# Row sums of the last two groups moved to VectorE, four signs to ScalarE, and the first group transposed in two halves, in a graph attention layer on one core

## The chip, the cores and the metric

The kernel runs on one core of one Trainium2 chip. The metric is device time in microseconds: the median of three runs of the kernel before is 278.36 us (277.78 to 278.63). Engines are named as the profile does: PE is TensorE (its weight loads PEld), DVE is VectorE, ACT is ScalarE, POOL is GpSimd, SP is SyncE. A name with q is an engine's queue of control instructions.

## What is computed

One graph attention layer behind a layer norm, with x of 4096 x 128 and an adjacency matrix of 4096 x 4096 (int32, about 0.2% ones):

```
h    = relu(layernorm(x));  Wh = h @ W
e    = leaky_relu((Wh @ a1)[:, None] + (Wh @ a2)[None, :], 0.2)
att  = softmax(where(adj > 0, e, -9e15), axis=1)
out  = x + elu(att @ Wh)
```

The exponential of a leaky ReLU of a sum s1 + s2 is a product of a row factor and a column factor, with one pair of factors where s1 + s2 is positive and another where it is negative. So att @ Wh needs two products of 0/1 matrices (the edges with a positive, and with a negative sum) with scaled rows of Wh. A row without any edge takes the mean of Wh over all nodes.

## The kernel before

**Tiling.** The 4096 nodes are G = 8 groups of 4 x 128 (B = 4 slots of a group). A group's output has GH = 8 halves of 2048 neighbours, r = 0 to 7; each is 16 pairs of matmuls (sum_a at line 1080, sum_b at line 1084) of 128 x 258 columns. In the first group the halves come as FIRST_ORDER says: (slot 0, first half), (1, first), (0, second), (1, second), then slots 2 and 3 in order; of the third and fourth half a first quarter is done ahead (quarter_masks, masks_behind_quarter).

**Start-up.** DVE takes moments of x (row_moments, row_stats), ACT or PE make normalised rows, PE transposes them (turn_h for groups 0 and 1, turn_x for the others), ACT stores them with a ReLU (store_hT), PE projects them (project), DVE reads s1 and s2 (read_s12), ACT makes the factors (factors), DVE scales the projected rows into a ring of three buffers, prod (scale_rows), ACT and POOL split them in two float16 parts, Y (high; line 389). keep_busy on PE is filler: matmuls of ones that nobody reads. spread_s1(0) makes the row of s1 of group 0, which the signs read. sum_rows(g) adds group g's rows of Wh to p_mean with four float32 matmuls (line 1053), each recorded as two; eight such calls make the mean. Those of groups 0 to 5 run in the start-up, by the table SUMMED; those of groups 6 and 7 run behind the first and second half of the first group.

**Each half.** DVE runs code_edges (line 441: the adjacency tile, int32, to bytes V), mask_b (line 449) and mask_a (line 453); mask_a releases the half on PE. They need signs of s1 + s2 in T8, which ACT makes with one Sign instruction for each slot of 128 neighbours (line 871), and DVE makes four of them for each of the first two groups (first_signs, line 489). ACT scales PE's sums into partB (scale_sums, line 938), DVE adds the other part (add_sums, line 629).

**The end of the first group.** Its order on DVE is written out by hand behind sum_parts and the other helpers: masks(0, 4), then a wait for e_ready, mean_summed, the third half and partB, then meanS (line 744), add_sums(0, 0), s1T, mmT and mmD, code and masks of half 5, add_sums(0, 1), code and masks of half 6, choose_path (from line 608: compares which set flag), first_signs of the second group, code and masks of half 7, add_sums(0, 2), code_edges(1, 0) and step(1, 0). Here step is mask_b(1, 0), code_edges(1, 1), mask_a(1, 0). Then every engine loads flag into a register (DVE at line 769, PE at 1169) and branches; a loop over the groups 1 to 6 and the last group follow, in which each half on DVE is one step of the same form, with parts of the previous group's end between.

## Time and profile before

| | us |
|---|---|
| median of three runs | 278.36 |
| the profiled execution: its time | 278.56 |
| its span, first to last instruction | 276.9 |
| PE busy | 267.5 |
| DVE busy | 244.9 |
| ACT busy | 190.3 |
| POOL busy | 44.5 |
| chain that ended last: share of PE | 85% |
| chain that ended last: share of DVE | 8% |

The busy sums are of the whole span, and they hide that the kernel has three stages: a start-up until the first masked matmul at 38.15 us, the first group until 70.27 us, and the loop. A row of the timeline merges neighbouring instructions of one form: its duration is then from the first start to the last end, and a float32 matmul counts as two.

### The profile page before, as it was taken

To read this page: it belongs to the slowest core of one execution; us is meant where nothing else is said; L and a number is where in the kernel's file an instruction comes from. 1 tells how busy PE (TensorE), PEld (TensorE's weight loads), DVE (VectorE), ACT (ScalarE), POOL (GpSimd) and SP (SyncE) were. 2 spreads that over 40 slices of the span, in tenths; PEclk is the share of its full clock that TensorE was granted. 3 is DMA by queue.
4 is the path that set the end of the run, shared out by engine and by line. 5 is a ranking of instruction groups with operands and counts; after the bars stand their busy time and mean duration, and the time that the engine had idled before them with its cause. 6 is when DMAs were issued, how large, how long until landed. Compare 5 with 4: busy or idle time off the path is not lost.

```text
span 276.9 us, 6655 instructions
## 1 busy us (share of the span) xinstructions
PE 267.5 (97%) x2317; PEld 233.5 (84%) x2317; DVE 244.9 (88%) x498; ACT 190.3 (69%) x331; POOL 44.5 (16%) x68
## 2 busy tenths in 40 slices
PE   7999999999999999999999999999999999999991
PEld 6888988888788888888888888888888888888880
DVE  5799999799999989987999789978997899789973
ACT  2599998679999877777777777777777778001020
POOL 5289992030000100010001000100010000100000
PEclk9999999999999999999999999999999999999997
DMA  7999708079998896887788868888789868100100
GB/s 237 417 436 438 308 0 305 0 289 424 424 336 321 337 367 253 322 343 277 289 305 341 301 272 305 310 331 303 296 310 334 303 246 329 76 2 0 40 25 19
DMA packets 7525, 73.18 MB, mean 264 GB/s; under 512 B 902, under 2 KB 1556, under 8 KB 3028
## 3 DMA queue, kind: packets, MB, share of 16 engines
q1 hardware_dynamic: 6624, 69.47, 65.9%
q0 software_dynamic: 736, 3.42, 3.2%
q8 instruction: 10, 0.16, 0.2%
q10 hardware_dynamic: 148, 0.07, 0.1%
q14 instruction: 7, 0.06, 0.1%
HBM read 70.85 MB, written 2.11 MB: 263 GB/s over the span
## 4 chain that ended last, share of the span: by engine, by line
PE 85%; DVE 8%; ACT 3%; issue 2%; DVEq 0%; POOL 0%; ACTq 0%; POOLq 0%
PE PB L1084 19%; PE PA L1080 19%; PE PR L1084 19%; PE TP L1080 19%; DVE V L441 2%; PE PJ L1015 2%; PE PB L1053 2%; ACT T_mem L871 1%; DVE WhM L476 1%; PE PT L1064 1%; DVE BT L449 1%; PE PJ L1064 1%; DVE WhM L629 1%; PE TP L1044 1%; PE TP L1043 1%
## 5 line engine op out<-in xcount | busy, mean ns | idle before, releaser
L871 ACT ACTIVATE T_mem<-s1row,s (+1 forms) x244 | 153.7, 709 | 1.5 <-issue 1.0
L1080 PE MATMUL PA<-Y,V 128*128 128x258 f16 x512 | 115.4, 272 | 0.7 <-DVE V L453 0.7
L1084 PE MATMUL PB<-Y,BT 128*128 128x258 f16 x512 | 115.4, 273 | 0.0
L1080 PE MATMUL TP<-Y,V 128*128 128x258 f16 x512 | 113.7, 272 | 0.1
L1084 PE MATMUL PR<-Y,BT 128*128 128x258 f16 x512 | 113.6, 273 | 0.0
L441 DVE TENSOR_SCALAR V<-adj_sb 128x2048 uint8<-128x2048 int32 x64 | 78.8, 1231 | 14.2 <-PE PR L1084 9.6
L1080 PEld LDWEIGHTS PA<-Y,V 128*128 128x128 fp8e4 x512 | 50.1, 98 | 8.2 <-issue 0.9
L1080 PEld LDWEIGHTS TP<-Y,V 128*128 128x128 fp8e4 x512 | 50.1, 98 | 7.6 <-issue 0.4
L1084 PEld LDWEIGHTS PB<-Y,BT 128*128 128x128 fp8e4 x512 | 49.5, 97 | 7.5
L1084 PEld LDWEIGHTS PR<-Y,BT 128*128 128x128 fp8e4 x512 | 49.5, 97 | 7.5
L453 DVE TENSOR_TENSOR V<-V,BT 128x512 int32<-128x512 int32 x62 | 43.2, 696 | 0.2
L449 DVE TENSOR_TENSOR BT<-V,T_mem 128x512 int32<-128x512 int32 x62 | 42.8, 691 | 0.3 <-DVE V L441 0.2
L407 POOL DMA_DIRECT2D out<-scratch x7 | 7.6, 1092 | 192.2 <-DVE scratch L663 192.2
L938 ACT ACTIVATE WhM<-PB,E 128x258 f32<-128x258 f32 x16 | 7.6, 475 | 26.9 <-PE PB L1084 26.9
L938 ACT ACTIVATE WhM<-PR,E 128x258 f32<-128x258 f32 x16 | 7.6, 473 | 23.5 <-PE PR L1084 23.5
L389 POOL TENSOR_TENSOR Y<-WhM,Y 128x258 f16<-128x258 f32 x28 | 21.7, 805 | 0.0
L947 ACT ACTIVATE scratch<-scratch 128x128 f32<-128x128 f32 x4 | 1.2, 310 | 15.7 <-DVE scratch L685 15.7
L363 POOL TENSOR_TENSOR rstd<-rstd,minushalf 128x4 f32<-128x4 f32 x8 | 10.0, 1255 | 0.6
L420 DVE BATCH_NORM_STATS2 stats<-x_sb 128x6 f32<-128x128 f32 x32 | 6.9, 277 | 3.4 <-DMA x_sb<-in_x 3.4
L886 ACT ACTIVATE Y<-WhM 128x1032 f16<-128x1032 f32 x8 | 8.5, 1068 | 1.7 <-DVE WhM L476 1.6
L629 DVE SCALAR_TENSOR_TENSOR WhM<-TP,E,WhM 128x258 f32<-128x258 f32 x16 | 7.7, 480 | 2.2 <-PE TP L1080 1.7
L1044 PE MATMUL TP<-negident,mv 128*128 128x128 f32 x48 | 9.3, 275 | 0.0
(117 smaller groups left out, 193.0 us busy)
## 6 DMA issues: line engine op xcount, KB each, us to landing
adj_sb<-in_adjT SPq DMA_DIRECT2D x30, 2048.0 KB, 7.7
adj_sb<-in_adjT SPq DMA_DIRECT2D x4, 1024.0 KB, 9.8
x_sb<-in_x SPq DMA_DIRECT2D x8, 256.0 KB, 4.0
out<-scratch POOLq DMA_DIRECT2D x7, 256.0 KB, 3.2
s1row<-s_rows POOLq DMA_DIRECT2D x1, 1536.0 KB, 10.8
out<-scratch SPq DMA_DIRECT2D x4, 64.0 KB, 2.0
BT<-in_W ACTq DMA_DIRECT2D x1, 64.0 KB, 3.3
BT<-in_a ACTq DMA_DIRECT2D x2, 0.5 KB
```

The source lines that it names most:

```text
L363: pool.tensor_tensor(rstd[:, slots(w)], rstd[:, slots(w)], minushalf[:, slots(w)], ALU.pow).then_inc(rstd_ready, 1)
L389: pool.tensor_tensor(Y[:, g * B + b, :, C:2 * C], prod[:, g % RING, b], Y[:, g * B + b, :, 0:C], ALU.subtract).then_inc(y_ready, 1)
L441: dve.tensor_scalar(V[:, r % R, :], adj_sb[:, b, hf * HC:(hf + 1) * HC], 0.0, float(EDGE), ALU.is_gt, ALU.mult).then_inc(v_ready, 1)
L449: dve.tensor_tensor(half_words(BT, r), half_words(V, r), signs, ALU.bitwise_and).then_inc(bt_ready, 1)
L453: dve.tensor_tensor(half_words(V, r), half_words(V, r), half_words(BT, r), ALU.bitwise_xor).then_inc(at_ready, 1)
L629: dve.scalar_tensor_tensor(both[:, b, :], PA[b % 2][:, 0:2 * C], E[:, 0, bass.ds(w * B + b, 1)], partB[:, b, :], ALU.mult, ALU.add).then_i ...
L871: act.activation(T8[:, (w + 1) % 2, s, :], s1row[:, bass.ds(w * GC, GC)], ACT.Sign, bias=s12[:, s, 1:2]).then_inc(signs_ready, count)
L886: act.activation(y_half(g, 0), prod[:, g % RING], ACT.Copy).then_inc(high_ready, 1)
L938: act.activation(partB[:, b, :], PB[b % 2][:, 0:2 * C], ACT.Copy, scale=E[:, 1, bass.ds(w * B + b, 1)]).then_inc(partB_ready, 1)
L1044: t = nc.tensor.matmul(TP[:, b * P:(b + 1) * P], mv[:, s, 0:1].to_broadcast([P, P]), negident[:, :], start=False, stop=True)
L1080: return nc.tensor.matmul(PA[b % 2][:, 0:2 * C], fp8_slot(V, r, s % HS), Y[:, s, 0, :], start=s == 0, stop=s == S - 1)
L1084: return nc.tensor.matmul(PB[b % 2][:, 0:2 * C], fp8_slot(BT, r, s % HS), Y[:, s, 1, :], start=s == 0 and not beside, stop=s == S - 1)
```

## The change

Six edits, in the order of the diff:

- The buffers both, partB, num and hp lie elsewhere in WhM, so that ring slots 0 and 1 of prod stay whole until the end of the first group.
- The first group is turned in halves: normalise_first does slots 0 and 1, then the reduction to Wext, then slots 2 and 3; turn_first on PE transposes two slots into TP and two into PA0, store_first on ACT copies each half. The filler of two matmuls (four records) behind it is gone. The copy of warep for a2 comes ahead of the stores, that for a1 behind them.
- The order of the start-up: on PE turn_h(1) and spread_s1(0) come behind project(0) and the zero matmul and ahead of project(1); on ACT factors(0) ahead of store_hT(1), and the row of s1 ahead of high(0); on DVE row_moments(3) behind scale_rows(0). sum_rows(w - 2) runs in each step w from 2 to 7.
- The row sums of groups 6 and 7: no sum_rows, but on DVE two multiplications of 128 x 512 by invf behind masks(0, 4), three additions of 512, 256 and 128 columns behind add_sums(0, 1), on PE one matmul against ones behind half 6, and on DVE one instruction that adds it to meanS, behind code_edges(1, 1). The wait for mean_ready 2 follows it, ahead of the load of flag.
- first_signs of the second group is gone; ACT makes these four signs too, and its signs of the second group are cut 10, 2, 12 and 8 instead of 7, 2, 9 and 10.
- masks(1, 0) comes ahead of code_edges(1, 1).

```diff
--- before.py
+++ after.py
...
-        partB = WhM[:, 0:B * 2 * C].rearrange("p (s c) -> p s c", s=B)
-        both = WhM[:, B * 2 * C:2 * B * 2 * C].rearrange("p (s c) -> p s c", s=B)
-        num = WhM[:, 4 * B * C:5 * B * C].rearrange("p (s c) -> p s c", s=B)
-        hp = WhM[:, 5 * B * C:5 * B * C + B * D].rearrange("p (s d) -> p s d", s=B)
+        both = WhM[:, 4 * B * C:6 * B * C].rearrange("p (s c) -> p s c", s=B)
+        partB = WhM[:, 6 * B * C:8 * B * C].rearrange("p (s c) -> p s c", s=B)
+        num = WhM[:, 0:B * C].rearrange("p (s c) -> p s c", s=B)
+        hp = WhM[:, B * C:B * C + B * D].rearrange("p (s d) -> p s d", s=B)
         Y = sb("Y", [P, S, 2, 2 * C], f16)
...
         p_row = PA[0]
+
+        p_first = PA[0][:, GC // 2:GC]
...
         h_act_ready = sem("h_act_ready")
+        first_turned = sem("first_turned")
+        first_hT_ready = sem("first_hT_ready")
         h_transposed = sem("h_transposed")
...
         mean_summed = sem("mean_summed")
+        rows_step = sem("rows_step")
+        last_mean_summed = sem("last_mean_summed")
         mean_ready = sem("mean_ready")
...
+        def last_rows(k):
+
+            return prod[:, (G - 2 + k) % RING, :, 0, 0:D]
+
         def per_slot(a, n):
...
-            def normalise_first():
+            def normalise_first(slots):
                 dve.wait_ge(rstd_ready, 1)
-                for b in range(B):
+                for b in slots:
                     dve.tensor_scalar(h_sb[:, 0, b, :], x_sb[:, b, :], mv[:, b, 0:1], rstd[:, b:b + 1],
...
                 dve.tensor_tensor(wa_prod[:, a, :], W_sb[:, :], p_a[:, a, :], ALU.mult).then_inc(wa_step, 1)
-            normalise_first()
+            normalise_first((0, 1))
             dve.wait_ge(wa_step, 2)
             dve.tensor_reduce(Wext[:, D:D + 2], wa_prod, AX.X, ALU.add).then_inc(wa_step, 1)
+            normalise_first((2, 3))
             dve.wait_ge(ssq_done, 1)
...
             read_s12(0)
-            row_moments(3)
...
                 dve.reciprocal(invf[:, g, :], prod[:, g % RING, :, 0, D]).then_inc(inv_ready, 1)
+                if g == 0:
+                    row_moments(3)
...
-            def step(w, r, last, read=True):
+            def step(w, r, last):
                 mask_b(w, r)
...
-                if r in (0, 2) and read:
+                if r in (0, 2):
                     add_sums(w - 1, r // 2 + 2)
...
             masks(0, 4)
+
+            dve.wait_ge(y_ready, S)
+            for k in range(2):
+                dve.wait_ge(prod_ready, G - 1 + k)
+                dve.wait_ge(inv_ready, G - 1 + k)
+                dve.tensor_tensor(last_rows(k), last_rows(k), per_slot(invf[:, G - 2 + k, :], D), ALU.mult).then_inc(rows_step, 1)
             dve.wait_ge(e_ready, 1)
-            dve.wait_ge(mean_summed, G)
+            dve.wait_ge(mean_summed, G - 2)
             dve.wait_ge(half_summed, 1 + FIRST_ORDER.index((0, 1)))
...
             add_sums(0, 1)
+            dve.wait_ge(rows_step, 2)
+            dve.tensor_tensor(last_rows(0), last_rows(0), last_rows(1), ALU.add).then_inc(rows_step, 1)
+            for k, n in enumerate((2, 1)):
+                dve.wait_ge(rows_step, 3 + k)
+                dve.tensor_tensor(last_rows(0)[:, 0:n, :], last_rows(0)[:, 0:n, :], last_rows(0)[:, n:2 * n, :],
+                                  ALU.add).then_inc(rows_step, 1)
             code_edges(0, 6)
...
             choose_path()
-            dve.wait_ge(wh_done, G)
-            dve.wait_ge(row_done, ROWS)
-            first_signs(G - 1, 2, 1)
             code_edges(0, 7)
...
             code_edges(1, 0)
+            masks(1, 0)
+            code_edges(1, 1)
+            dve.wait_ge(last_mean_summed, 1)
             dve.wait_ge(mean_ready, 1)
-            dve.wait_ge(dve_signs, 2 * DVE_SIGNS + B)
-            step(1, 0, False, False)
+            dve.scalar_tensor_tensor(meanS[:, 0:D], PX[:, 0:D], 1.0 / N, meanS[:, 0:D], ALU.mult,
+                                     ALU.add).then_inc(mean_ready, 1)
+            dve.wait_ge(mean_ready, 2)
...
             act.wait_ge(wa_step, 3)
-            for a in (1, 0):
+            def repeat_wa(a):
                 act.activation(warep[:, a, :], ones[:, :], ACT.Copy,
                                scale=Wext[:, D + a:D + a + 1]).then_inc(warep_ready, 1)
+
+            def store_first():
+
+                act.wait_ge(first_turned, 1)
+                act.activation(hT[:, 0:B // 2, :], TP[:, 0:GC // 2].rearrange("p (s q) -> p s q", s=B // 2),
+                               ACT.Relu).then_inc(first_hT_ready, 1)
+                act.wait_ge(h_transposed, 1)
+                act.activation(hT[:, B // 2:B, :], p_first.rearrange("p (s q) -> p s q", s=B // 2),
+                               ACT.Relu).then_inc(hT_ready, 1)
...
-            store_hT(0)
+            repeat_wa(1)
+            store_first()
+            repeat_wa(0)
             normalise(1)
+            factors(0)
             store_hT(1)
-            factors(0)
+            act.wait_ge(row_done, 1)
+            act.activation(s1row[:, 0:GC], p_row, ACT.Copy).then_inc(row_stored[0], 1)
+            high(0)
             factors(1)
-            high(0)
             store_hT(2)
             high(1)
-            act.wait_ge(row_done, 1)
-            act.activation(s1row[:, 0:GC], p_row, ACT.Copy).then_inc(row_stored[0], 1)
             act.wait_ge(row_stored[0], 1)
...
             act.wait_ge(row_stored[1], 1)
-            signs(1, 0, 7)
+            signs(1, 0, 10)
             act.wait_ge(e_ready, 1)
             scale_sums(0, 0, True)
-            signs(1, 7, 9)
+            signs(1, 10, 12)
             scale_sums(0, 1, True)
-            signs(1, 9, 18)
+            signs(1, 12, 24)
             scale_sums(0, RT, True)
-
-            signs(1, 18, S - B - 1)
-            signs(1, S - B - 1, S - B, 1 + B)
+            signs(1, 24, S)
             act.wait_ge(rows_loaded, 16)
...
+            def turn_first():
+
+                pe.wait_ge(h_ready, B // 2)
+                for b in range(B // 2):
+                    t = nc.tensor.transpose(TP[:, b * P:(b + 1) * P], h_sb[:, 0, b, :], ident[:, :])
+                t.then_inc(first_turned, 1)
+                pe.wait_ge(h_ready, B)
+                for b in range(B // 2):
+                    t = nc.tensor.transpose(p_first[:, b * P:(b + 1) * P], h_sb[:, 0, B // 2 + b, :], ident[:, :])
+                t.then_inc(h_transposed, 1)
+
             def turn_h(w):
-                if w:
-                    pe.wait_ge(h_act_ready, w * B)
-                    pe.wait_ge(hT_ready, w)
-                else:
-                    pe.wait_ge(h_ready, B)
+                pe.wait_ge(h_act_ready, w * B)
+                pe.wait_ge(hT_ready, w)
+                pe.wait_ge(first_hT_ready, 1)
                 for b in range(B):
...
-            turn_h(0)
-            keep_busy(PJ[:, 0, :], 2)
-            pe.wait_ge(hT_ready, 1)
+            turn_first()
+            pe.wait_ge(first_hT_ready, 1)
             pe.wait_ge(warep_ready, 1)
...
             project(0)
-            turn_h(1)
...
             nc.tensor.matmul(PB0[:, :], zero.to_broadcast([1, P]), zero.to_broadcast([1, 512]), start=True, stop=False)
+            turn_h(1)
+            spread_s1(0)
             project(1)
...
-            SUMMED = {3: (0,), 4: (1,), 5: (2,), 6: (3, 4), 7: (5,)}
             for w in range(ROWS, G):
                 turn_x(w)
-                if w == ROWS:
-                    spread_s1(0)
-                for g in SUMMED.get(w, ()):
-                    sum_rows(g)
+                sum_rows(w - 2)
                 project(w)
...
                     t.then_inc(half_summed, 1)
-                    if first and r == 0:
-                        sum_rows(G - 2)
                     if first and r == 1:
...
                                 sum_b(rr, rr - 2, s)
-                        sum_rows(G - 1)
...
                         nc.tensor.matmul(PX[:, 0:2], ones[0:2, :], mmD[:, :], start=True, stop=True).then_inc(mm_spread, 1)
+                    if first and r == R + 2:
+                        pe.wait_ge(rows_step, 5)
+                        pe.wait_ge(mmB_ready, 1)
+                        nc.tensor.matmul(PX[:, 0:D], ones[:, :], last_rows(0)[:, 0, :], start=True,
+                                         stop=True).then_inc(last_mean_summed, 1)
                     if not ((first or last) and r + 1 == GH):
...
                 pe.wait_ge(half_summed, GH)
-                pe.wait_ge(mean_ready, 1)
+                pe.wait_ge(mean_ready, 2)
                 pe.sem_inc(g_enter, 1)
```

## Rows read from the trace of the kernel before

**Rows 1.** Busy time of each engine by stretch, instructions in brackets, clock, DMA.

```profile
20.00:25.00 5.00, 4.95 (x42) 4.76 (x42) 4.86 (x16) 4.96 (x9) 4.92 (x7) 1.00 0.99 419
...
150.00:200.00 50.00, 50.00 (x450) 43.52 (x448) 44.20 (x75) 38.42 (x65) 1.83 (x2) 1.00 0.80 298
```

**Rows 2.** Timeline of PE, start-up: start, us, engine, line, tiles, count, idle before.

```profile
7.36 1.06 PE L1034 MATMUL TP<-ident,scratch 128*128 128x128 f32 x4
...
8.21 1.06 PE L1015 MATMUL PJ<-ones 128*128 128x128 f32 x4
...
9.11 1.22 PE L1091 MATMUL PR<-T_mem,warep 128*128 128x256 f32 x2
...
10.12 1.24 PE L1064 MATMUL PT<-Wext,T_mem 128*128 128x130 f32 x8
...
11.20 0.60 PE L1034 MATMUL TP<-ident,scratch 128*128 128x128 f32 x4
...
15.27 1.02 PE L1075 MATMUL PA<-T_mem,warep 128*128 128x512 f32 x2
```

**Rows 3.** Timeline of ACT in the same stretch.

```profile
8.46 0.60 ACT L866 ACTIVATE T_mem<-TP 128x512 f32<-128x512 f32 x1 [0.22 <-PE TP L1034]
...
11.83 0.60 ACT L866 ACTIVATE T_mem<-TP 128x512 f32<-128x512 f32 x1 [1.25 <-PE TP L1034]
...
12.33 0.48 ACT L881 ACTIVATE WhM<-s,shift 128x4 f32<-128x4 f32 x2
```

**Rows 4.** Timeline of DVE in the same stretch.

```profile
10.36 0.42 DVE L550 TENSOR_REDUCE shift<-PR 128x1 f32<-128x256 f32 x1 [0.94 <-PE PR L1091]
...
11.40 0.17 DVE L459 COPY s<-PT 128x8 f32<-128x8 f32 x1 [0.36 <-PE PT L1064]
...
11.48 0.86 DVE L420 BATCH_NORM_STATS2 stats<-x_sb 128x6 f32<-128x128 f32 x4
...
12.84 1.23 DVE L476 TENSOR_TENSOR WhM<-PT,WhM 128x1024 f32<-128x1024 f32 x1 [0.49 <-ACT WhM L881]
...
14.89 1.22 DVE L476 TENSOR_TENSOR WhM<-PJ,WhM 128x1024 f32<-128x1024 f32 x1
```

**Rows 5.** Timeline of DVE from the first group to the second.

```profile
51.28 0.69 DVE L453 TENSOR_TENSOR V<-V,BT 128x512 int32<-128x512 int32 x1
...
53.54 0.29 DVE L744 TENSOR_SCALAR meanS<-PB 128x128 f32<-128x128 f32 x1 [1.57 <-ACT WhM L938]
...
61.47 1.68 DVE L489 TENSOR_SCALAR T_mem<-s1row,stats 128x512 int8<-128x512 f32 x4
...
65.04 0.69 DVE L453 TENSOR_TENSOR V<-V,BT 128x512 int32<-128x512 int32 x1
...
67.46 0.69 DVE L449 TENSOR_TENSOR BT<-V,T_mem 128x512 int32<-128x512 int32 x1 [0.20 <-DVE V L441]
...
68.07 1.22 DVE L441 TENSOR_SCALAR V<-adj_sb 128x2048 uint8<-128x2048 int32 x1
...
71.55 0.69 DVE L453 TENSOR_TENSOR V<-V,BT 128x512 int32<-128x512 int32 x1
...
77.79 0.69 DVE L635 TENSOR_TENSOR WhM<-WhM 128x516 f32<-128x516 f32 x1
```

**Rows 6.** Timeline of ACT in the first group.

```profile
46.28 4.38 ACT L871 ACTIVATE T_mem<-s1row,s 128x512 int8<-128x512 f32 x7
...
52.93 0.48 ACT L938 ACTIVATE WhM<-PB,E 128x258 f32<-128x258 f32 x1 [2.27 <-PE PB L1084]
```

**Rows 7.** Timeline of PE: a row sum, the eighth half's start, the second group's start.

```profile
49.77 1.05 PE L1053 MATMUL PB<-WhM,invf 128*128 128x128 f32 x8
...
65.88 0.27 PE L1080 MATMUL TP<-Y,V 128*128 128x258 f16 x1
...
70.27 0.27 PE L1080 MATMUL PA<-Y,V 128*128 128x258 f16 x1 [0.66 <-DVE V L453]
```

**Rows 8.** Line 769 on the DVE queue: duration ns min/median/max, first and last start.

```profile
L769 DVEq TENSOR_LOAD <-flag x1: 551/551/551, 68.2 to 68.2; - x1
```


## The prediction

> **What bounds the kernel now.** I read the table of stretches first. From 150 to 200 us PE is busy all the time and DVE 88% of it; a matmul takes 50.00 / 450 = 0.111 us there, a half of 32 so 3.56 us [rows 1]. The loop is bound by PE and the change leaves its body alone, so what counts is when it starts, and whether its first halves find their masks. The start-up looks otherwise: from 20 to 25 us PE, DVE, ACT and POOL are busy 4.95, 4.86, 4.96 and 4.92 us of 5 [rows 1]. There no engine alone sets the pace, and a gain at the front comes through only if all four get it.
>
> The first group is read in the timelines. On PE the second group's first matmul, at 70.27, follows 0.66 us of idle, and its releaser is a mask on DVE, not PE's own work [rows 7]. The reader is to see that the end of the first group is a chain on DVE: behind masks(0, 4) DVE stands idle 1.57 us for ACT's partB, starts meanS at 53.54, and from there to the eighth half's mask_a at 65.04 it hardly rests; PE starts that half at 65.88, 0.84 us behind the start of the mask [rows 5, 7]. I take these 0.84 us as the hand-over from mask_a's start to PE everywhere. In the loop the second group's second half needs mask_a at 71.55, so it could start at 72.39 and does, by PE's pace, at 70.27 + 3.56 = 73.83: a lead of 1.44 us [rows 5, 7]. That is the lead that the change eats into or not.
>
> **PE's work.** Two sum_rows of 0.9 us each (1.05 us recorded for eight, the last one's end overlapping) go, one float32 matmul of two passes, about 0.2 us, comes [rows 7]. That is 1.6 us off PE in the first group, but they don't count as such: PE then waits for DVE's masks from the sixth half on. The changed buffers add no instruction, and I cost them at nothing; the six sum_rows of the start-up change places, not number.
>
> **DVE in the first group.** The two multiplications of 512 columns go into the idle ahead of meanS. Nearest row: 516 columns of float32 took 0.69 us [rows 5]. The next instruction starts some 0.09 us ahead of such an end where it doesn't need the result (11.40 + 0.17 against 11.48 [rows 4]), so each costs 0.60. DVE is free at 51.28 + 0.69 - 0.08 = 51.89 and done with both at 53.09. PartB must be there too: ACT now makes ten signs ahead of it, seven took 4.38 us and three more take 3 x 0.61, which gives 52.49, and the copy takes 0.4 to 0.5 more, 52.94, DVE at 53.05 [rows 6]. So meanS starts at 53.09 instead of 53.54: 0.45 us gained. The cover is the idle; without it the 1.2 us would be the price.
>
> The three additions lie bare behind add_sums(0, 1). The first is the same 0.69; a 128-column instruction took 0.29 [rows 5], and the line between them gives 0.42 for 256 columns: 1.40 us. The bounds are 0.6 (three short instructions that overlap) and 2.1 (three times 0.69). The four first_signs that go took 1.68, 1.6 with the overlap [rows 5]. So the eighth half's mask_a starts at 65.04 - 0.45 + 1.40 - 1.60 = 64.39, and PE starts that half some 0.6 us earlier; the four signs on ACT cost it 4 x 0.61 = 2.4 us, which its idle of 2.27 us ahead of partB and what it has behind the sixth half cover [rows 6]. If that cover were short, mask_b(1, 1) would wait for it.
>
> **Masks ahead of a code.** mask_a(1, 0) no longer stands behind code_edges(1, 1) of 1.22 us, which started at 68.07 [rows 5]. By this PE could start the second group without any idle, 0.6 + 0.66 = 1.3 us earlier than now, and 1.4 with the rest of the gap; the load of flag on PE lies ahead of the end of the eighth half and hides. That is not the end of it.
>
> **The added wait.** Now DVE runs code_edges(1, 1), then the instruction that adds the last sums to meanS, and then its queue stands at the wait for mean_ready 2 until that has ended. Behind this wait are queued the load of flag, the branch, and mask_b(1, 1), for which PE's second half waits. In the kernel before, the load starts at 68.2, when mask_b of 67.46 has ended (67.46 + 0.69 = 68.15), and its 0.55 us and the register work run beneath code_edges and mask_a [rows 5, 8]. Now nothing covers them. I take 0.35 us for the addition (128 columns took 0.29 [rows 5], its operand comes through a chain), 0.05 for the hand-over and 1.3 from the load's start to mask_b: the load's 0.55 and about the same again for the register work and the branch; bounds 0.55 and 1.5. Sum 1.7 us. The Trainium skill, page Perfetto Trace Analysis, section Per-engine timelines, says that a sequencer is ready for its next instruction only when a control instruction's own wait and execution are over; the row with the load agrees: it started at 68.2 and not when the queue had reached it.
>
> So mask_a(1, 1): before it stood 71.55 - 53.54 = 18.01 us behind meanS [rows 5]. Now 53.09 + 18.01 + 1.40 - 1.60 + 1.70 = 72.60, and PE starts the second group's second half at 73.44 instead of 73.83. The gain of the first group is 0.39 us, and PE stands idle about 0.9 us between the first and second half of the second group: it reached the first half early in vain. From there DVE needs about 2.4 us for a half (two masks of 0.60 and a code of 1.14, each less the overlap [rows 5]) and PE 3.56, so it gets its lead back, and nothing later is late.
>
> **The start-up.** PE transposes two slots from 7.36 in half the 0.85 us, ACT takes them up 0.25 us later as at 8.46 and copies in about 0.4 instead of 0.5, so s2_spread's matmul starts at 8.45 instead of 9.11 [rows 2, 3]; project(0) then ends about 0.5 us earlier than 11.20, and DVE reads it at 10.9 instead of 11.40. The second copy and the reordered warep delay ACT's normalise(1) by some 0.15 us. What counts more is that factors(0) no longer stands behind store_hT(1): DVE reads at 11.40, ACT makes the factors only at 12.33, and scale_rows(0) starts at 12.84 after 0.49 us of idle [rows 3, 4]. Now it starts at about 10.9 + 0.2 + 0.5 = 11.6. The row moments of 0.8 us then follow it, where before they filled the wait [rows 4]; 11.6 + 1.2 + 0.8 = 13.6, and 0.8 for the small instructions ahead of scale_rows(1) give 14.4 to 14.5 instead of 14.89. PE's project(1) has spread_s1(0) of 0.9 us [rows 2] ahead of it and ends at 13.1, in time. I take 0.5 us, with bounds 0 (one of the four full engines keeps its time) and 1.0. The timeline names next to no idle of DVE from 14.89 to 51.89, so they come through to meanS. If ACT or POOL, as full as DVE [rows 1], did not follow, they would not.
>
> **The sum.** 0.39 + 0.5 = 0.9 us. Against the profiled execution: span 276.9 to 276.0, its time 278.56 to 277.67. The median lies 0.2 below that execution, so 277.5.
>
> **The rivals.**
> - The flag's load hides after all, so that PE keeps what it gained. For it: DVE's queue ran ahead of its engine before [rows 8]. Against: here the wait for mean_ready has the engine's own last result as its condition. Then 1.4 + 0.5 = 1.9 us, 276.5.
> - The start-up gives nothing, as one of the full engines sets it [rows 1]. Then 0.4 us, 278.0.
> - Slower: PE's clock. Four transposes at 7.36 take 0.85 us to the next row, four at 11.20 only 0.60 recorded with the last one's tail: a pass of 0.21 against 0.11 us, the lower of the two levels (1.2 GHz) against the higher (2.4 GHz) [rows 2]. Ahead of the rise PE had been busy without a break, and the four filler passes at 8.21 were part of that [rows 2]; they are gone, and PE now idles some 0.25 us ahead of s2_spread. If the rise then comes so late that project(0), turn_h(1), spread_s1(0) and project(1) (1.1 + 0.5 + 0.9 + 1.0 = 3.5 us) run at the lower level, they cost up to 3.5 us more; half of it, 1.7 us, gives 279.2, all of it 281. It decides from 0.9 us on. Against it: apart from the filler and this idle PE's work up to there is the same. By the Trainium skill, TensorE: Matmul & The Clock Gate, section What's actually happening, the throttled clock is the default and activity releases it; the rows agree that it rose only under work.
> - The additions and the load of flag at their upper bounds (0.7 + 0.2 us more) and no gain at the front: 0.5 us slower, 278.9; a small share.
>
> **How the numbers follow.** Forecast 60%, hidden load 15%, no gain at the front 13%, late clock or the upper bounds 12%. The forecast's own range is 276.8 to 278.2. A measurement of this kernel can tell 0.3%, 0.84 us, from no change, and the forecast's 0.9 lies on that edge: half of it counts as faster. So faster 0.3 + 0.15, same 0.28 + 0.12, slower 0.15 with the rest. The range reaches from the hidden load to some way into the slower cases: 276.2 to 278.8.
>
> **What would show it.** In the changed kernel: the first scale_rows at about 11.6 and the second at 14.4; meanS about 0.9 us earlier than 53.54; PE's eighth half about 1.1 us earlier than 65.88; the second group's first matmul 1.8 to 1.9 us earlier than 70.27 with no idle ahead; then an idle of about 0.9 us on PE ahead of the second half, whose releaser is mask_a, and on DVE an idle above 1 us ahead of mask_b(1, 1). No such idle on DVE makes the load's rival right; passes of 0.21 us behind 10.2 us the clock's; DVE idle in the start-up the third.

## The result, and the profile after

Over 20 runs the changed kernel takes 278.84 us (278.12 to 280.82), the kernel before 278.15 us (277.66 to 278.86, 20 runs): ratio 1.0025, 95% interval 1.0014 to 1.0037. It became 0.7 us slower, where 0.9 us less had been forecast. The profiled execution has a span of 277.6 us.

The timeline of DVE after answers to [rows 4, 5]; line 482 is the small multiplication that makes fr, 451 code_edges, 499 first_signs, 463 mask_a, 762 and 789 meanS, 641 add_sums, 459 mask_b:

```profile
6.17 0.49 DVE L542 TENSOR_TENSOR BT<-BT,PR 128x128 f32<-128x128 f32 x2 [0.33 <-DMA BT<-in_W]
...
11.94 1.23 DVE L486 TENSOR_TENSOR WhM<-PT,WhM 128x1024 f32<-128x1024 f32 x1 [0.56 <-ACT WhM L915]
...
14.94 1.22 DVE L486 TENSOR_TENSOR WhM<-PJ,WhM 128x1024 f32<-128x1024 f32 x1
...
17.60 0.17 DVE L472 TENSOR_TENSOR s<-PT,rstd 128x8 f32<-128x8 f32 x1
...
18.74 0.52 DVE L482 TENSOR_TENSOR fr<-WhM,rstd 128x8 f32<-128x8 f32 x1
...
20.52 1.67 DVE L451 TENSOR_SCALAR V<-adj_sb 128x2048 uint8<-128x2048 int32 x1
...
29.03 2.92 DVE L499 TENSOR_SCALAR T_mem<-s1row,stats 128x512 int8<-128x512 f32 x4
...
52.69 0.69 DVE L463 TENSOR_TENSOR V<-V,BT 128x512 int32<-128x512 int32 x1
...
54.50 0.28 DVE L762 TENSOR_SCALAR meanS<-PB 128x128 f32<-128x128 f32 x1
54.70 0.48 DVE L641 SCALAR_TENSOR_TENSOR WhM<-PA,E,WhM 128x258 f32<-128x258 f32 x1
...
65.70 0.69 DVE L463 TENSOR_TENSOR V<-V,BT 128x512 int32<-128x512 int32 x1
...
69.29 1.22 DVE L451 TENSOR_SCALAR V<-adj_sb 128x2048 uint8<-128x2048 int32 x1
...
70.43 0.28 DVE L789 SCALAR_TENSOR_TENSOR meanS<-PT,meanS 128x128 f32<-128x128 f32 x1
...
72.25 0.69 DVE L459 TENSOR_TENSOR BT<-V,T_mem 128x512 int32<-128x512 int32 x1 [1.53 <-ACT T_mem L905]
...
73.99 0.68 DVE L463 TENSOR_TENSOR V<-V,BT 128x512 int32<-128x512 int32 x1
```

The reader is to see two things. From the first meanS on it goes as forecast, only shifted: mask_a(0, 4) starts at 52.69 instead of 51.28, meanS 1.81 us behind it (forecast 53.09 - 51.28), the eighth half's mask_a at 65.70 (64.39 + 1.41 = 65.80), and the mask that PE waits for at 73.99 (72.60 + 1.41 = 74.01). Ahead of that, the start-up lost 1.41 us where 0.5 had been expected as a gain. Scale_rows(0) came 0.9 us earlier, scale_rows(1) at 14.94 against 14.89, and from there DVE lost: 0.52, 1.67 and 2.92 us stand for what the kernel before did in 0.13, 1.20 and 2.08. That is 1.70 us more, of which 1.36 are left from scale_rows(1) to mask_a(0, 4), as some instructions between got shorter. Its rows of the same lines (472, 441, 489), from the timeline of DVE before:

```profile
17.48 0.15 DVE L462 TENSOR_TENSOR s<-PT,rstd 128x8 f32<-128x8 f32 x1
...
18.61 0.13 DVE L472 TENSOR_TENSOR fr<-WhM,rstd 128x8 f32<-128x8 f32 x1
18.78 1.23 DVE L476 TENSOR_TENSOR WhM<-PT,fr 128x1024 f32<-128x1024 f32 x1
...
20.00 1.20 DVE L441 TENSOR_SCALAR V<-adj_sb 128x2048 uint8<-128x2048 int32 x1
...
26.39 0.64 DVE L472 TENSOR_TENSOR fr<-WhM,rstd 128x8 f32<-128x8 f32 x1
...
28.46 2.08 DVE L489 TENSOR_SCALAR T_mem<-s1row,stats 128x512 int8<-128x512 f32 x4
```

No engine is named as a releaser of this time: it stands in the durations. I call 0.13, 1.20 and 2.08 the short pattern, and 0.52, 1.67 and 2.92 the long one. PE after, the page's line numbers being 1107 for project and 1123 for sum_a:

```profile
9.08 1.20 PE L1133 MATMUL PR<-T_mem,warep 128*128 128x256 f32 x2
...
10.09 1.08 PE L1107 MATMUL PT<-Wext,T_mem 128*128 128x130 f32 x8
...
55.28 0.27 PE L1123 MATMUL PA<-Y,V 128*128 128x258 f16 x1 [1.03 <-issue]
...
74.82 0.27 PE L1123 MATMUL PA<-Y,V 128*128 128x258 f16 x1 [0.80 <-DVE V L463]
```

The last row is the idle that the held flag load makes, 0.80 us ahead of the second group's second half (forecast 0.9), in the place of the 0.66 us ahead of its first [rows 7]. The load itself now starts when meanS has ended (70.43 + 0.28 = 70.71), and not at 68.2 [rows 8]:

```profile
L794 DVEq TENSOR_LOAD <-flag x1: 557/557/557, 70.8 to 70.8; - x1
```

### The profile page after: what moved, and what is told of

Its sections match the earlier page's. It is cut to its first block, busy times and chain, and to the rows that moved or that the text cites. A ratio compares the mean times of both kernels' runs of the same rounds, so it can differ in the third digit from the quotient of the medians.

```text
span 277.6 us, 6626 instructions
## 1 busy us (share of the span) xinstructions
PE 265.6 (96%) x2299; PEld 231.0 (83%) x2299; DVE 247.5 (89%) x500; ACT 192.9 (69%) x336; POOL 44.3 (16%) x68
## 4 chain that ended last, share of the span: by engine, by line
PE 75%; DVE 13%; issue 5%; ACT 4%; DMA 2%; DVEq 1%; ACTq 0%
PE PR L1127 18%; PE TP L1123 18%; PE PB L1127 17%; PE PA L1123 17%; DVE V L451 3%; DVE BT L459 2%; DMA BT<-in_W 2%; DVE T_mem L499 1%; ACT T_mem L905 1%; DVE V L463 1%; ACT Y L920 1%; DVE fr L482 1%; PE PT L1107 1%; DVE WhM L641 1%; ACT WhM L915 1%
## 5 line engine op out<-in xcount | busy, mean ns | idle before, releaser
L905 ACT ACTIVATE T_mem<-s1row,s (+1 forms) x248 | 156.3, 709 | 2.8 <-issue 2.4
L399 POOL TENSOR_TENSOR Y<-WhM,Y 128x258 f16<-128x258 f32 x28 | 23.3, 865 | 0.0
L1086 PE MATMUL TP<-ident,x_sb 128*128 128x128 f32 x48 | 9.3, 275 | 0.0
```

Of the source, the lines that this page charges most:

```text
L399: pool.tensor_tensor(Y[:, g * B + b, :, C:2 * C], prod[:, g % RING, b], Y[:, g * B + b, :, 0:C], ALU.subtract).then_inc(y_ready, 1)
L905: act.activation(T8[:, (w + 1) % 2, s, :], s1row[:, bass.ds(w * GC, GC)], ACT.Sign, bias=s12[:, s, 1:2]).then_inc(signs_ready, count)
L1086: nc.tensor.matmul(TP[:, b * P:(b + 1) * P], x_sb[:, s, :], ident[:, :], start=True, stop=False)
```

## The experiments

Each was timed in five rounds, the two with POOL cut in three, against the kernel before on the same chip. Times are medians, ratios those to that kernel before. The chips differ from one set of runs to another, and the kernel before takes 277.94 to 278.50 us in these sets, so between sets the ratios are the better measure.

**First group or start-up.** The first kernel has the hunks of the first group and of what is behind it (the buffers, last_rows, the row sums on VectorE, ACT's four signs, masks(1, 0) ahead of code_edges(1, 1)), with the old start-up; of its diff against the kernel before:

```diff
+            dve.wait_ge(mean_summed, G - 2)
...
+            masks(1, 0)
+            code_edges(1, 1)
+            dve.wait_ge(last_mean_summed, 1)
```

The second has the hunks of the start-up alone (the halves, the new order on PE, ACT and DVE, sum_rows(w - 2)):

```diff
-            normalise_first()
+            normalise_first((0, 1))
...
+            normalise_first((2, 3))
...
-            store_hT(0)
+            repeat_wa(1)
+            store_first()
+            repeat_wa(0)
             normalise(1)
-            store_hT(1)
             factors(0)
+            store_hT(1)
```

> The changes of the first group and behind it, with the start-up of the kernel before. My theory: the forecast's first-group part was right (0.39 us gained) and the whole miss lies in the start-up, so the time is 0.3 to 0.5 us below the kernel before, meanS starts at about 53.1 and PE's second half of the second group at about 73.4. Rival: the row sums on VectorE and the held load of the flag cost more than forecast; then it is as slow as the changed kernel, 0.5 to 0.8 us above the kernel before.

> The changes of the start-up (halves, order on PE, ACT and DVE, sum_rows by w - 2), with the first group of the kernel before. My theory: VectorE meets POOL's subtractions at other places between 15 and 35 us and its instructions there take longer; masks(0, 4) ends later than 51.9, by 0.7 to 1.4 us, and the time is 0.8 to 1.3 us above the kernel before. Rival: the start-up gives what was forecast and the late W load of the one profile hid it; then 0.3 to 0.5 us below the kernel before.

The first group alone: 277.71 us, 0.9986 (0.9976 to 0.9997), 0.40 us below the kernel before (278.11), where the forecast's part for the first group was 0.39. The start-up alone: 279.41 us, 1.0046 (1.0031 to 1.0060), 1.30 us above it. The sum, 0.9 us, is what the change as a whole costs, 0.7, within the intervals. The whole miss lies in the start-up.

**The held load of the flag.** The wait moves to where meanS is first read, into sum_parts and into the other side of the branch: in e3_all_flag_free in the changed kernel, in e4_first_group_flag_free in e1_first_group_only.

```diff
                                      ALU.add).then_inc(mean_ready, 1)
-            dve.wait_ge(mean_ready, 2)
...
                 dve.wait_ge(end_step, e + 2)
+                dve.wait_ge(mean_ready, 2)
                 for b in range(B):
```

> The changed kernel with the wait for mean_ready 2 moved from ahead of the flag's load into sum_parts, where meanS is read first. My theory: the load and branch hide under code_edges(1, 1) and mask_a again, mask_b(1, 1) starts 1.5 us earlier, and PE no longer idles 0.8 us ahead of the second group's second half: 0.8 us below the changed kernel, near the kernel before. Rival: PE's wait has another cause (signs of ACT, a tile); then nothing moves.

> The first-group changes alone, with the wait for mean_ready 2 moved as well. My theory: 0.39 + 0.8 to 0.9 us, so 1.2 us below the kernel before, with the second group's first matmul at about 68.9 and no idle behind it. Rival as for the run before: no more than the first-group changes alone give.

The changed kernel with the wait moved: 277.70 us, 0.9988 (0.9979 to 0.9997), against 1.0025 with the wait: 1.0 us. With the old start-up 276.64 us, 0.9949 (0.9936 to 0.9962), against 277.71: 1.07 us. DVE of the first of the two:

```profile
70.36 0.28 DVE L790 SCALAR_TENSOR_TENSOR meanS<-PT,meanS 128x128 f32<-128x128 f32 x1
...
70.78 0.69 DVE L459 TENSOR_TENSOR BT<-V,T_mem 128x512 int32<-128x512 int32 x1
...
72.53 0.68 DVE L463 TENSOR_TENSOR V<-V,BT 128x512 int32<-128x512 int32 x1
```

mask_b(1, 1) starts 0.42 us behind meanS instead of 1.82, and PE no longer waits there. The row of mask_b(1, 1) after names ACT's signs as the releaser of its 1.53 us of idle; that they go with the wait alone shows that it was the held load. It cost 1.0 us, as the forecast's first rival had it (1.9 against 0.9).

**Phase or work.** Is it the place where VectorE meets POOL (the phase) that costs, or the new order of the work? In e5_before_pad, one more small instruction on VectorE, behind the two that make e_bias and ahead of scale_rows(1), in the kernel before (the first hunk); in e6_factors_first, factors(1) ahead of high(0) in e3_all_flag_free (the second).

```diff
+                    for i in range(1):
+                        dve.tensor_scalar(pad[:, i:i + 1], shift[:, 0:1], 1.0, None, ALU.mult)
...
-            high(0)
             factors(1)
+            high(0)
```

> The kernel before with one more VectorE instruction of one column behind the two that make e_bias, so that scale_rows(1) starts some 0.1 us later against POOL. Theory of the phase: a shift of 0.1 us is enough to turn the meetings of VectorE and POOL over, so VectorE's small multiplication at 18.6 takes 0.5 instead of 0.13 us, code_edges behind it 1.66 instead of 1.20, first_signs 2.9 instead of 2.1, and the time rises by 1.0 to 1.3 us. Rival, that a change of order and not of phase costs: 0.1 us more and no longer instructions.

> The changed kernel with the unheld flag load and with factors(1) ahead of high(0) on ScalarE, so that scale_rows(1) does not wait for it and starts 0.1 us earlier. Theory of the phase: VectorE gets the short pattern of the kernel before back (0.13, 1.20 and 2.1 us), and the time falls by 1.3 us against the run with the unheld flag load alone, to about 276.5. Rival of the order: 0.1 us less at most.

Both left the time: 277.78 us, 1.0001 (0.9984 to 1.0018), and 277.69 us, 0.9992 (0.9983 to 1.0002), the same as 277.70. The rivals held, in this form. The table below shows why: neither moved the distance that counts.

**POOL's work cut.** Each of its 28 subtractions takes one column instead of 258, and two memsets clear the rest; the low parts of Y are left out of the sums. The edit is put on the kernel before (e7_before_short_pool) and on e2_startup_only (e8_startup_short_pool).

```diff
-                    pool.tensor_tensor(Y[:, g * B + b, :, C:2 * C], prod[:, g % RING, b], Y[:, g * B + b, :, 0:C],
+                    pool.tensor_tensor(Y[:, g * B + b, :, C:C + 1], prod[:, g % RING, b, :, 0:1], Y[:, g * B + b, :, 0:1],
...
+            dve.memset(Y[:, 0:14, :, C:2 * C], 0.0)
...
+                    pool.memset(Y[:, 14:28, :, C:2 * C], 0.0)
```

> The kernel before with POOL's 28 subtractions for Y cut to one column each; the rest of the low parts of Y is zero (memsets ahead of the start-up), so these parts of the sums are left out. It shows the start-up without most of POOL's work. If POOL slows VectorE there, code_edges and first_signs take their bare 1.2 and 1.7 us, masks(0, 4) ends 2 us or more earlier than 51.9, and the time falls by 1 us or more. If it does not, only the memsets show, within 1 us.

> The changed start-up with the first group of the kernel before, POOL cut in the same way (low parts of Y left out). Theory: without POOL's subtractions the changed start-up is the faster one, by 0.2 to 0.5 us against the run before this, where with them it was 1.3 us slower. Rival, that its order costs on PE or ScalarE: it stays 1 us or more slower than the run before this.

280.09 us (1.0073, 1.0058 to 1.0089) and 278.78 us (1.0022, 1.0008 to 1.0037). The expected fall of the first did not come: the memset on VectorE took 3.1 us at the front, scale_rows(0) started 1.7 us later (14.56 against 12.84), and PE's first masked matmul 1.36 us later (39.51 against 38.15). VectorE itself needed much less: from scale_rows(1) to mask_a(0, 4) it took 33.99 us, where with POOL's work it took 36.39, but then it stood idle 3.60 us for the partB that PE and ACT make. In e8_startup_short_pool this stretch took 34.14 us, against 37.72 with POOL's work. So POOL's work costs the old order 2.4 us and the changed one 3.6, and without it the two orders are almost equal on VectorE. Between the two kernels, which both have the memset, the changed start-up is now the faster one by the medians, 1.3 us, where with POOL's work it was 1.3 us slower; the spans of their profiled executions lie only 0.2 us apart (278.2 and 278.0), so the sign is shown and the size is not. Durations in the first, where the first code_edges also took 1.20 instead of 1.46:

```profile
21.67 1.20 DVE L443 TENSOR_SCALAR V<-adj_sb 128x2048 uint8<-128x2048 int32 x1
...
29.65 1.73 DVE L491 TENSOR_SCALAR T_mem<-s1row,stats 128x512 int8<-128x512 f32 x4
```

**The meeting itself.** POOL's first four subtractions, before:

```profile
15.82 3.48 POOL L389 TENSOR_TENSOR Y<-WhM,Y 128x258 f16<-128x258 f32 x4
...
20.52 3.06 POOL L389 TENSOR_TENSOR Y<-WhM,Y 128x258 f16<-128x258 f32 x4
```

and after:

```profile
15.75 3.48 POOL L399 TENSOR_TENSOR Y<-WhM,Y 128x258 f16<-128x258 f32 x4
...
20.45 3.49 POOL L399 TENSOR_TENSOR Y<-WhM,Y 128x258 f16<-128x258 f32 x4
```

Of the 28 before, one by one, with the shortest, the median and the longest duration in ns:

```profile
L389 POOL TENSOR_TENSOR Y<-WhM,Y x28: 647/656/1642, 15.8 to 42.6; 128x258 f16<-128x258 f32 x28
```

A subtraction takes 0.65 us; the second of the first four takes 1.64, beside code_edges(0, 0), which I read as POOL held up by VectorE. A VectorE instruction gets longer in its turn. What differs is how far behind the first subtraction (15.82 and 15.75) the multiplication of fr starts. I call this the distance: 18.61 - 15.82 = 2.79 us before, 18.74 - 15.75 = 2.99 after. The fourth subtraction by itself, before and then after, shows what it means:

```profile
18.65 0.66 POOL L389 TENSOR_TENSOR Y<-WhM,Y 128x258 f16<-128x258 f32 x1
```

```profile
18.58 0.65 POOL L399 TENSOR_TENSOR Y<-WhM,Y 128x258 f16<-128x258 f32 x1
```

Before, the multiplication starts at 18.61, ahead of this subtraction, and takes 0.13 us. After, it starts at 18.74, 0.16 us behind the subtraction's start, and ends at 19.26, 0.03 us behind the subtraction's end (18.58 + 0.65 = 19.23).

So I moved this distance by itself: three small instructions behind code_edges(0, 0) in the kernel before, some 0.2 us (e10_before_pad_code, the first hunk); then one, range(1) for range(3) (e14_before_pad_one); and one small POOL instruction, in e3_all_flag_free (e17_all_pool_pad) and in the changed kernel itself (e18_after_pool_pad; the second hunk).

```diff
                 if g in (1, 2, 3):
                     code_edges(0, g - 1)
+                if g == 1:
+                    for i in range(3):
+                        dve.tensor_scalar(pad[:, i:i + 1], shift[:, 0:1], 1.0, None, ALU.mult)
...
+            for i in range(1):
+                pool.tensor_tensor(pad[:, 0:4], minushalf[:, 0:4], minushalf[:, 4:8], ALU.add)
             for g in range(G - 1):
```

> The kernel before with three more VectorE instructions of one column behind code_edges(0, 0), some 0.2 us in all, so that the multiplication behind read_s12(2) starts 3.0 us behind POOL's first subtraction. Theory of the meeting: it takes 0.5 us, code_edges(0, 1) 1.66, first_signs 2.9, and the time rises by 1.0 to 1.4 us for 0.2 us of work. Rival, that the meeting is not what makes the pattern: at most 0.2 us more.

> The kernel before with one small VectorE instruction instead of three behind code_edges(0, 0), some 0.07 us. Theory of a meeting with a boundary: the multiplication starts 2.86 us behind POOL's first subtraction, short of the boundary between 2.8 and 3.0, and the time stays within 0.2 us of the kernel before; or just behind it, and all of the 1.45 us of the three comes at once. Rival, that lateness costs in proportion: 0.5 us more.

> The changed kernel with the unheld flag load (277.7 us), with one small POOL instruction of 0.28 us more ahead of its first subtraction. Theory of the meeting: POOL comes later, so VectorE's multiplication stands 2.7 us behind the first subtraction, takes 0.13 us, and the short pattern returns: more work and 1.0 to 1.4 us less time, 276.3 to 276.8. Rival: the pattern stays, and the time is 277.6 to 278.0.

> The changed kernel as it is, the flag's load still held, with one small POOL instruction more ahead of its first subtraction. Theory: the start-up's and the first group's gains both show, 0.4 + 0.4 us as forecast, and only the held load remains of the losses: 277.1 to 277.6, 0.5 to 0.9 us below the kernel before and 1.3 us below the changed kernel. Rival, that the held load and the long pattern cover each other: 276.2 to 276.8 or 278.5 and more.

Three small instructions: 279.56 us, 1.0052 (1.0040 to 1.0064), 1.45 us more for 0.2 us of work. DVE and POOL of that run:

```profile
17.22 0.26 DVE L566 TENSOR_SCALAR pad<-shift 128x1 f32<-128x1 f32 x3
...
18.54 0.53 DVE L473 TENSOR_TENSOR fr<-WhM,rstd 128x8 f32<-128x8 f32 x1
...
20.33 1.67 DVE L442 TENSOR_SCALAR V<-adj_sb 128x2048 uint8<-128x2048 int32 x1
...
28.84 2.91 DVE L490 TENSOR_SCALAR T_mem<-s1row,stats 128x512 int8<-128x512 f32 x4
...
52.49 0.69 DVE L454 TENSOR_TENSOR V<-V,BT 128x512 int32<-128x512 int32 x1
```

```profile
15.56 3.48 POOL L390 TENSOR_TENSOR Y<-WhM,Y 128x258 f16<-128x258 f32 x4
```

It is the changed kernel's long pattern in the old kernel: 18.54 - 15.56 = 2.98, then 0.53, 1.67, 2.91 us. One small instruction: 278.39 us, 1.0014 (1.0002 to 1.0026), 0.45 us more; its profiled execution has the short pattern at 2.85, and its twelve times run from 277.61 to 278.93, so whether it crosses in some executions stays open. The POOL instruction: 276.23 us, 0.9941 (0.9928 to 0.9954), 1.47 us less than without it by the medians and 1.3 by the ratios (0.9988 without), for more work:

```profile
18.06 0.13 DVE L485 TENSOR_TENSOR fr<-WhM,rstd 128x8 f32<-128x8 f32 x1
...
19.45 1.20 DVE L454 TENSOR_SCALAR V<-adj_sb 128x2048 uint8<-128x2048 int32 x1
...
27.90 2.09 DVE L502 TENSOR_SCALAR T_mem<-s1row,stats 128x512 int8<-128x512 f32 x4
...
50.71 0.69 DVE L466 TENSOR_TENSOR V<-V,BT 128x512 int32<-128x512 int32 x1
```

```profile
15.07 0.20 POOL L396 TENSOR_TENSOR pad<-minushalf 128x4 f32<-128x4 f32 x1
...
15.22 3.50 POOL L402 TENSOR_TENSOR Y<-WhM,Y 128x258 f16<-128x258 f32 x4
```

It is the fastest kernel of the study, 1.7 us below the kernel before. With the flag's load still held, e18_after_pool_pad: 277.49 us, 0.9968 (0.9958 to 0.9977). That is the changed kernel plus 0.2 us of POOL's work, and by the medians 1.35 us faster than the changed kernel, by the ratios 1.6 (0.9968 against 1.0025).

**Which edit of the start-up.** On the way I took the edits back, singly and in pairs. The hunks below are, in their order: the table of the sums instead of sum_rows(w - 2), put on e3_all_flag_free (e9_all_sums_as_before; e11_before_sums_early is the reverse, sum_rows(w - 2) in the kernel before); spread_s1(0) in its old place, with the copy of its row, on e9 (e12_all_old_spread; e13_startup_old_spread is the same start-up with the old first group); and the order of factors(0) and row_moments(3) alone, on e4_first_group_flag_free (e16_first_group_order). e15_first_group_halves is e4 with the halves alone.

```diff
+            SUMMED = {3: (0,), 4: (1,), 5: (2,), 6: (3, 4), 7: (5,)}
...
-                sum_rows(w - 2)
+                for g in SUMMED.get(w, ()):
+                    sum_rows(g)
...
-            spread_s1(0)
             project(1)
...
                 turn_x(w)
+                if w == ROWS:
+                    spread_s1(0)
...
             read_s12(0)
-            row_moments(3)
...
+                if g == 0:
+                    row_moments(3)
...
             normalise(1)
-            store_hT(1)
             factors(0)
+            store_hT(1)
```

> The changed kernel with the unheld flag load, and with sum_rows of the start-up back in the table of the kernel before (none in the step of group 2, two in that of group 6). Theory: sum_rows(0) ahead of project(2) ends that projection 0.2 us too late for VectorE, read_s12(2) waits, and the small multiplication behind it starts 3.0 instead of 2.8 us behind POOL's first subtraction and falls behind another of them; with the table back VectorE gets the short pattern (0.13, 1.20, 2.1 us), masks(0, 4) ends at 51.5 to 51.9, and the time falls by 1.0 to 1.4 us against the run with the unheld flag load alone, to 276.3 to 276.7. Rival, that the order on ScalarE or the halves cost: it stays within 0.3 us of 277.7.

> The kernel before with sum_rows(w - 2) in each step and nothing else of the change; spread_s1(0) stays in the step of group 2, so project(2) ends 0.9 us later. Theory: VectorE waits for it 0.6 us and meets POOL elsewhere: 0.6 to 1.4 us slower than the kernel before. Rival: the PE's order has no weight, as two sums fewer stand in the step of group 6: no change.

> The changed kernel with the unheld flag load, the row sums in the old table, and spread_s1(0) and the copy of its row back in their old places. Theory: spread_s1(0) ahead of project(1) puts turn_x(2), the copy of it and project(2) 0.2 to 0.3 us late; with it back VectorE reads s12(2) without a wait, keeps the short pattern (0.13, 1.20, 2.1 us), and the time is 276.2 to 276.7, 1.0 to 1.4 us below the run with the unheld flag load alone. Rival, that the halves or the order on ScalarE make the long pattern: 277.4 to 277.9 as before.

> The changed start-up alone, with spread_s1(0), its copy and the row sums in their old places: halves, warep's order, factors(0) ahead of store_hT(1) and row_moments(3) behind scale_rows(0) remain. Theory: the short pattern, and the forecast's gain of the start-up shows, 0 to 0.5 us below the kernel before, where the whole changed start-up was 1.3 us above it. Rival: 1.0 us or more above it.

> The first-group changes with the unheld flag load (276.6 us, 1.5 below the kernel before) and of the start-up the halves alone. Theory: the halves bring the first projection forward for PE and VectorE alike, VectorE reads s12(2) without a wait, the pattern stays the short one, and the time is 276.2 to 276.8. Rival, that the halves make the long pattern: 277.5 to 278.0.

> The first-group changes with the unheld flag load and of the start-up factors(0) ahead of store_hT(1) and row_moments(3) behind scale_rows(0) alone. Theory: ScalarE's copy for project(1) comes 0.3 us later, with it turn_x(2) and project(2); VectorE waits for it, the small multiplication comes 3.0 us behind POOL's first subtraction and takes 0.5 us, the long pattern follows, and the time is 277.6 to 278.2. Rival, that the order is harmless and only all edits together are late: 276.4 to 276.9.

My theories that the table of the sums, then spread_s1(0), made VectorE late both fell, and so did the one that the order alone did. For each run, from the timelines in us: the distance (fr's start less that of POOL's first subtraction); fr; first_signs; from scale_rows(1) to mask_a(0, 4); then the median and the ratio.

| run | distance | fr | first_signs | to mask_a(0, 4) | median | ratio |
|---|---|---|---|---|---|---|
| before | 2.79 | 0.13 | 2.08 | 36.39 | 278.15 | 1 |
| e1_first_group_only | 2.80 | 0.13 | 2.09 | 36.39 | 277.71 | 0.9986 |
| e4_first_group_flag_free | 2.79 | 0.13 | 2.09 | 36.40 | 276.64 | 0.9949 |
| e5_before_pad | 2.79 | 0.13 | 2.08 | 35.90 | 277.78 | 1.0001 |
| e15_first_group_halves | 2.80 | 0.13 | 2.08 | 36.36 | 276.54 | 0.9955 |
| e16_first_group_order | 2.79 | 0.13 | 2.08 | 36.37 | 276.68 | 0.9957 |
| e17_all_pool_pad | 2.84 | 0.13 | 2.09 | 36.45 | 276.23 | 0.9941 |
| e18_after_pool_pad | 2.85 | 0.13 | 2.08 | 36.44 | 277.49 | 0.9968 |
| e14_before_pad_one | 2.85 | 0.13 | 2.09 | 36.43 | 278.39 | 1.0014 |
| e9_all_sums_as_before | 2.98 | 0.52 | 2.92 | 37.74 | 277.72 | 0.9989 |
| e10_before_pad_code | 2.98 | 0.53 | 2.91 | 37.86 | 279.56 | 1.0052 |
| after | 2.99 | 0.52 | 2.92 | 37.75 | 278.84 | 1.0025 |
| e12_all_old_spread | 2.99 | 0.52 | 2.91 | 37.83 | 277.56 | 0.9978 |
| e13_startup_old_spread | 2.99 | 0.52 | 2.91 | 37.84 | 279.17 | 1.0050 |
| e2_startup_only | 3.00 | 0.52 | 2.91 | 37.72 | 279.41 | 1.0046 |
| e3_all_flag_free | 3.00 | 0.52 | 2.91 | 37.71 | 277.70 | 0.9988 |
| e6_factors_first | 3.00 | 0.52 | 2.91 | 37.85 | 277.69 | 0.9992 |
| e11_before_sums_early | 3.44 | 0.14 | 2.08 | 37.02 | 278.88 | 1.0029 |

The halves alone and the order alone keep the short pattern. The runs e12 and e13 have both and show the long one, but they also keep two smaller edits of the start-up: high(0) ahead of factors(1) on ACT, and turn_h(1) behind the zero matmul on PE. So which combination it takes stays open. In the long runs read_s12(2) starts some 0.1 us behind the end of code_edges(0, 0), about when project(2) ends (after: 17.60, project(2) at 16.44 + 1.12 = 17.56); before, it started right at that end.

In all eight runs with the long pattern fr starts 0.14 to 0.16 us behind the start of POOL's fourth subtraction and ends 0.02 to 0.03 us behind its end. In all nine with the short one it starts at most 0.02 us behind that start. In e11 VectorE waits for project(2) until fr starts at 19.19, when that subtraction is as good as over (18.58 + 0.65 = 19.23): it pays little more than the wait, 0.6 us to mask_a(0, 4) and 0.8 us in all (1.0029, 1.0018 to 1.0039).

The distance is not everything. In e5 the second multiplication of fr takes 0.61 us and the third 0.13, where before has 0.14 and 0.64, and the stretch to mask_a(0, 4) is 0.5 us shorter; no run shows why. It gives no time: meanS waits for ACT's partB, which PE releases, and starts at 53.57 against 53.54.

## Why the prediction was wrong

**The step that failed** is the start-up's, "I take 0.5 us, with bounds 0 (one of the four full engines keeps its time) and 1.0". Its lower bound excluded a loss: the forecast named POOL as an engine that might keep its own time, and counted VectorE's instructions there at the durations of the trace of before, as if POOL's work beside them had no share in these. Measured is 1.30 us of loss (e2). What the runs show in its place: these durations depend on where VectorE's instructions meet POOL's, and a shift of 0.2 us between the two engines turned what would likely have been a gain of some tenths into this loss. The trace of before held the sign of it: 0.64 us for a multiplication of eight columns at 26.39 beside 0.13 at 18.61, four signs in 2.08 us at 28.46 and in 1.68 at 61.47, where POOL is idle [rows 5].

**The gain that was forecast there shows once the meeting is moved, and the meeting cost more.** The profiled execution of the changed kernel hides it, as its W arrived late (the wait at 6.17) and set all behind it back: s2_spread's matmul starts at 9.08, forecast 8.45. In that of e17 it starts at 8.60, scale_rows(0) at 11.10 (forecast 11.6) and scale_rows(1) at 14.26 (14.4). Some of this is luck: TensorE's passes were of the shorter kind by then, and in that of e18, where they were not, scale_rows(1) starts at 14.86, no earlier than the 14.89 before. With the short pattern, the ratio is 0.9941 with the changed start-up (e17) and 0.9949 with the old one (e4), and with the load held 0.9968 (e18) and 0.9986 (e1). That is 0.2 and 0.5 us; the first two intervals overlap and the other two just touch, so a gain is likely and its size uncertain. With the meeting moved, the change as it stands is 0.9 us below the kernel before (e18), which is the forecast's difference, but only with a POOL instruction that the forecast's kernel did not have. The price of the pattern is 1.3 to 1.6 us (e18 against the changed kernel, e10 and e17 against their bases).

**The first group** was right in its sum: 0.39 forecast, 0.40 measured (e1); the multiplications took 1.20 us for 1.20 (53.30 to 54.50), the additions 59.42 + 0.75 - 58.71 = 1.46 for 1.40. One wait in it was missed: PE stood idle 1.03 us ahead of the fifth half, at 55.28, about as long as it takes until add_sums(0, 0), which now stands behind the multiplications, has ended (54.70 + 0.48); the row itself names no engine. It cost nothing, as VectorE's masks come later still.

**The added wait** was right: 1.82 us from the start of meanS to mask_b(1, 1) (70.43 to 72.25), forecast 1.70, and 1.0 us of the time, as forecast (1.9 - 0.9).

**The rivals.** The late clock came in part, in some executions: s2_spread's matmul and project(0) took 0.70 and 1.06 us in e17's, 1.20 and 1.08 in the changed kernel's, and 1.22 and 1.50 in e18's (below). Against e17 that is 0.9 us on PE in e18, of which 0.6 are left at scale_rows(1), and not 1.7. It does not explain the miss: the ratios above are over all executions, and the long pattern stands in profiled executions of either kind (e6 and e13 with 0.70, e2 and e3 with 1.22). The upper bounds of the additions played no part. That a full engine keeps its time was the nearest, and too mild.

## What to carry to other kernels

Where two engines are both full and hold each other up, durations are not constants. Look which instruction of the other engine is running when each of the short ones starts, and count a gain at the front of such a stretch only if that stays so. Test it with a small idle instruction on either side, which costs 0.1 to 0.2 us and here was worth 1.3 or more. Put a wait that only the reader of a value needs at the reader, and not ahead of a register load and a branch. And a slow result of six edits can hold a good part: measured apart, the first group's part gave 0.4 us and, with the wait moved, 1.5.

## What the runs showed of the hardware

The step of the pattern is sharp: 0.13 us of distance (2.85 against 2.98) separates 36.4 from 37.8 us for the same VectorE instructions. That POOL's subtractions lengthen VectorE's instructions is shown by e7 and e8, where with short ones the stretch takes 34.0 and 34.1 us, and four signs 1.73. At the first meeting the runs also show how: the small multiplication, which reads WhM and rstd, takes 0.13 us when it starts ahead of the subtraction or within 0.02 us of its start, and when it starts 0.14 to 0.16 us behind, it ends only with the subtraction. Scale_rows(2), which reads PT and fr, is not held: it took 1.23 us beside the same subtraction in the kernel before (18.78). By what order the later and longer instructions take turns is not worked out here.

TensorE's passes change from the longer to the shorter kind, the two levels that the forecast read as 1.2 and 2.4 GHz, at other times in other executions; the granted clock reads 1.00 from 6 us on in all of them, so the level is read from the passes alone. PE in that of e18_after_pool_pad, with no idle named ahead of the first row:

```profile
8.59 1.22 PE L1136 MATMUL PR<-T_mem,warep 128*128 128x256 f32 x2
...
9.60 1.50 PE L1110 MATMUL PT<-Wext,T_mem 128*128 128x130 f32 x8
```

and in that of e15_first_group_halves, where the same two passes took 0.70 us, behind an idle of 0.25 us:

```profile
8.56 0.70 PE L1133 MATMUL PR<-T_mem,warep 128*128 128x256 f32 x2 [0.25 <-ACT T_mem L892]
```

Scale_rows(1) starts at 14.05 in one execution of the changed start-up (e6, s2_spread's passes in 0.70 us) and at 14.97 in another (e9, in 1.22). This can be part of why the times of one kernel spread over half a microsecond and more; no run sets it apart.
